# Reordering GpSimd's and ScalarE's work in the attention steps of a cross-attention and mixture-of-experts kernel

## The edit

GpSimd computes the value products of a step ahead of `second_rstd`. Its number of keys is no longer 11 for every tile but 9 to 15. ScalarE makes the first two tiles of a group's `xn2` one step later, in the step in which it makes the last two. The 32 weight scalings lie in steps 3, 4, 5, 7, 8, 9, 11, 12 and 13 instead of 3, 6, 7, 10 and 11; two more of each of steps 7 and 11 stand earlier in the step.

```diff
--- before.py
+++ after.py
@@ -298,10 +298,16 @@
             sem(n) for n in ("cleared", "tokens_set", "token_step", "whose_ready", "kept_psum"))
 
         POOL_SET, EPS_SET = 17, 8
-        SHARES = {3: 4, 6: 8, 7: 6, 10: 8, 11: 6}
-        assert sum(SHARES.values()) == E * FC
+        SHARES = {3: 4, 4: 3, 5: 3, 7: 3, 8: 2, 9: 4, 11: 3, 12: 2, 13: 4}
+        MORE = {7: 2, 11: 2}
+        assert sum(SHARES.values()) + sum(MORE.values()) == E * FC
         AHEAD = 2
-        POOL_KEYS = 11
+        POOL_KEYS = (12, 12, 12, 12, 12, 12, 12, 15, 9, 9, 9, 14, 9, 9)
+
+        def pool_keys(t):
+
+            return POOL_KEYS[t] if t < POOL_TILES else 0
+
         NORM, LOGITS, PLACES = 6, 7, 8
         EARLY_TABLE = EARLY_G * G + 3
         POOL_TILES = NT - 2
@@ -595,8 +601,6 @@
 
                 def step(g, j):
 
-                    if a := group_at(g, j, NORM):
-                        second_rstd(a[0])
                     a = tile_at(g, j, 1)
                     if a and a[0] < POOL_TILES:
                         t, b = a
@@ -605,7 +609,9 @@
                         pool.wait_ge(p_normed, t + 1)
                         if second_on(t):
                             pool.wait_ge(zT_psum, t - 1)
-                        values(pool, t, b, 0, POOL_KEYS).then_inc(pv_pool, 1)
+                        values(pool, t, b, 0, pool_keys(t)).then_inc(pv_pool, 1)
+                    if a := group_at(g, j, NORM):
+                        second_rstd(a[0])
                     for lag in range(PLACES + 1, PLACES + 1 + G):
                         if a := group_at(g, j, lag):
                             to_send = sends(a[0])
@@ -723,10 +729,14 @@
 
                     if a := tile_at(g, j, 1):
                         exponentials(a[0])
+                    if a := group_at(g, j, LOGITS):
+                        normed(a[0], 0, G // 2)
                     if a := tile_at(g, j, 3):
                         residual(a[0])
                         second_mean(a[0])
                         second_squares(a[0])
+                    if g * G + j in MORE:
+                        value_scales(MORE, g * G + j, sum(SHARES.values()))
                     if a := group_at(g, j, LOGITS):
                         normed(a[0], G // 2)
                     if a := tile_at(g, j, 0):
@@ -752,9 +762,7 @@
                             act.wait_ge(s_psum, t - (G - 1))
                         nc.scalar.copy(xnT[:, quarter_of(j, -2), :], bank[0][:, 0:P]).then_inc(xnT_ready, 1)
                     if g * G + j in SHARES:
-                        value_scales(g * G + j)
-                    if a := group_at(g, j, NORM):
-                        normed(a[0], 0, G // 2)
+                        value_scales(SHARES, g * G + j)
                     if a := tile_at(g, j, 2):
                         z_turned(a[0])
                     if a := tile_at(g, j, -3):
@@ -762,13 +770,13 @@
                     if a := group_at(g, j, PLACES):
                         gates_in(a[0])
 
-                def value_scales(now):
+                def value_scales(shares, now, first=0):
 
                     if now == min(SHARES):
                         act.wait_ge(ld_w1, 16)
                         act.wait_ge(sv_ready, 1)
-                    first = sum(SHARES[n] for n in SHARES if n < now)
-                    for c in range(first, first + SHARES[now]):
+                    first += sum(shares[n] for n in shares if n < now)
+                    for c in range(first, first + shares[now]):
                         chunk = w1_sb[:, c * P:c * P + P]
                         nc.scalar.activation(chunk, chunk, ACT.Copy, scale=sv_col[:, c:c + 1]).then_inc(w1_scaled, 1)
 
@@ -1331,8 +1339,9 @@
                     v.tensor_tensor(shifted[:, b, :, :], scores,
                                     neg_max[:, b, :].unsqueeze(2).to_broadcast([P, H, H]), ALU.add).then_inc(s_shifted, 1)
 
-                def value_share(t, first=POOL_KEYS, end=H):
-
+                def value_share(t, first=None, end=H):
+
+                    first = pool_keys(t) if first is None else first
                     dve.wait_ge(p_normed, t + 1)
                     if second_on(t):
                         dve.wait_ge(zT_psum, t - 1)
```

## What the kernel has to compute

```python
# cross attention, 16 heads of 8 values per token
xn = layernorm(x)
Q_, K_, V_ = xn.reshape(.., H, 8) @ Wq + bq, ctx.reshape(.., H, 8) @ Wk + bk, ctx.reshape(.., H, 8) @ Wv + bv
attn = softmax(einsum('blhk,blgk->blhg', Q_, K_) / sqrt(64))
x = x + einsum('blhg,blgv->blhv', attn, V_).reshape(.., 1024) @ Wo + bo
# mixture of experts, top 2 of 8
xb = layernorm(x)
probs = softmax(xb @ router_w); gate, index = top_k(probs, 2)
v = xb @ (wv[index] * sv[index])
y = gelu(xb @ (w[index] * s[index]))
x = x + sum_k gate_k * ((v * y) @ (w1[index] * s1[index]))
```

## Baseline

| | |
|---|---|
| time, median of 3 runs | 240.18 us (238.86 to 240.37) |
| the profiled execution: its time, its span | 240.04 us, 238.3 us |
| TensorE matmuls, busy | 222.9 us (94%) |
| VectorE, busy | 183.3 us (77%) |
| GpSimd, busy | 147.3 us (62%) |
| ScalarE, busy | 130.9 us (55%) |
| GpSimd's value products (L365), 14 of 11 keys | 40.1 us, 2865 ns each |
| ScalarE's weight scalings (L773), 32 | 9.9 us |
| scatters to `routed` (L629), 32 | 36.5 us, 1140 ns each |
| chain that ended last, share by engine | TensorE 55%, VectorE 16%, GpSimd 9%, issue 9% |

### Its profile

How to read it: one execution, slowest core, us unless ns; L and a number is a source line. 1 busy time by engine, 2 the same in 40 slices (tenths; PEclk the granted TensorE clock), 3 DMA queues, 4 the chain that set the end, 5 groups by cost and what they waited for, 6 DMA issues and landing times.

```text
span 238.3 us, 6269 instructions
## 1 busy us (share of the span) xinstructions
PE 222.9 (94%) x1855; PEld 212.7 (89%) x1855; DVE 183.3 (77%) x437; ACT 130.9 (55%) x361; POOL 147.3 (62%) x165
## 2 busy tenths in 40 slices
PE   7998999999799979799799999999999999999995
PEld 6996889999698969698599998988999999999994
DVE  2698979988989998999965866777665655766784
ACT  2405555675876686455587855444555545555430
POOL 6968544564469868897876465756455333697130
PEclk9979999999999999999999999999999999999999
DMA  4989999999910000001231032112333300001726
GB/s 112 299 166 407 363 274 351 376 379 380 367 45 25 14 22 34 25 11 45 55 96 38 22 89 72 47 44 59 90 104 90 90 22 26 21 24 28 259 64 207
DMA packets 25954, 31.25 MB, mean 131 GB/s; under 512 B 2572, under 2 KB 17328, under 8 KB 25794
## 3 DMA queue, kind: packets, MB, share of 16 engines
q1 hardware_dynamic: 20380, 24.63, 33.1%
q0 software_dynamic: 2432, 4.77, 6.3%
q10 hardware_dynamic: 3110, 1.47, 2.1%
HBM read 16.26 MB, written 14.85 MB: 131 GB/s over the span
## 4 chain that ended last, share of the span: by engine, by line
PE 55%; DVE 16%; POOL 9%; issue 9%; DMA 4%; DVEq 3%; ACT 2%; SPq 0%; POOLq 0%; ACTq 0%
PE bank L1146 21%; PE bank L1165 10%; PE bank L1018 7%; POOL routed L629 6%; PE bank L1065 4%; PE bank L952 3%; DVE qk L1298 3%; POOL pv L365 2%; DMA pv<-expert_out 2%; DVEq L1532 2%; PE bank L1130 1%; DVEq L1513 1%; PE bank L1027 1%; PE bank L1073 1%; DVE yo L1534 1%
## 5 line engine op out<-in xcount | busy, mean ns | idle before, releaser
L689 POOL DMA_INDIRECT expert_out<-yo,xs x36 | 37.1, 1030 | 34.8 <-DVE yo L1534 19.2
L365 POOL TENSOR_TENSOR pv<-probs,ctx_sb 128x1408 f32<-128x1408 f32 x14 | 40.1, 2865 | 22.0 <-DVE probs L1349 22.0
L629 POOL DMA_INDIRECT routed<-rows,pos x32 | 36.5, 1140 | 15.8 <-DMA routed<-rows,pos 6.5
L1146 PE MATMUL bank<-xsT,g_tile 128*128 128x128 f32 x312 | 42.0, 278 | 1.5 <-DVE g_tile L1516 1.5
L1165 PE MATMUL bank<-w_sb,hid 128*128 x312 | 41.5, 276 | 0.1
L1146 PE MATMUL bank<-xsT,v_tile 128*128 128x128 f32 x312 | 41.2, 275 | 0.0
L1146 PEld LDWEIGHTS bank<-xsT,g_tile 128*128 128x128 f32 x312 | 37.9, 192 | 3.1 <-DVE g_tile L1516 2.7
L1516 DVE TENSOR_TENSOR g_tile<-g_sb,g_scale 128x512 f32 x39 | 27.1, 696 | 16.6 <-issue 9.7
L1165 PEld LDWEIGHTS bank<-w_sb,hid 128*128 128x128 f32 x312 | 38.0, 192 | 0.4 <-issue 0.4
L1146 PEld LDWEIGHTS bank<-xsT,v_tile 128*128 128x128 f32 x312 | 38.0, 192 | 0.0
L1298 DVE TENSOR_TENSOR qk<-bank,ctx_ig 128x2048 f32<-128x2048 f32 x16 | 36.5, 2284 | 1.9 <-ACT ctx_ig L715 1.5
(11 more groups left out here) (197 smaller groups left out, 327.5 us busy)
## 6 DMA issues: line engine op xcount, KB each, us to landing
routed<-pad_rows SPq DMA_DIRECT2D x4, 2080.0 KB, 20.4
xs<-routed SPq DMA_DIRECT2D x39, 65.0 KB, 1.9
g_sb<-in_L_ffn_w_dram SPq DMA_DIRECT2D x1, 2048.0 KB, 11.3
g_scale<-in_L_ffn_s_dram SPq DMA_DIRECT2D x1, 2048.0 KB, 16.2
v_sb<-in_L_ffn_wv_dram SPq DMA_DIRECT2D x1, 2048.0 KB, 28.3
pv<-expert_out SPq DMA_DIRECT2D x3, 512.0 KB, 4.9
x_sb<-in_x_dram SPq DMA_DIRECT2D x4, 256.0 KB, 5.8
ctx_sb<-in_ctx_dram SPq DMA_DIRECT2D x4, 256.0 KB, 6.2
```

What stands on the lines that cost most here:

```text
L365: return eng.tensor_tensor(pv[:, b, g0:g1, :, :], probs[:, b, :, g0:g1].rearrange("p h g -> p g h").unsqueeze(3).to_broadcast([P, many, H, ...
L629: pool.indirect_dma_start(out=routed[:, :], out_offset=bass.IndirectOffsetOnAxis(ap=pos[:, m % TOP, m // TOP:m // TOP + 1], axis=0), in_=r ...
L689: pool.indirect_dma_start(out=expert_out[:, :], out_offset=bass.IndirectOffsetOnAxis(ap=xs_i[:, t % XB, P:P + 1], axis=0), in_=yo[:, t % X ...
L1146: mm = nc.tensor.matmul(psum[:, n * P:n * P + P], weights[:, c % 2, n * P:n * P + P], xsT[:, c % 2, :], start=True, stop=True)
```

## A guess before measuring

It took attention to decide, with TensorE and VectorE both nearly full there. Late xn2 3.3 us, less 2.0 and 0.3 us gained, made 1.0 us slower, plus a little for GpSimd's lateness: 241.3 us, range 238.4 to 243.8 us.

## Timing with the edit

Change in run time: +3.6%.

The changed kernel takes 248.48 us (median of 10 runs, 247.38 to 249.25) against 239.69 us (238.86 to 240.80, also 10 runs) before: 1.036 times as long, 95% interval 1.033 to 1.038, or 8.8 us more. The profiled execution took 248.69 us, its span is 246.9 us.

What follows compares the result with a forecast made beforehand.

Steps and rivals of the forecast that it cites:

- The attention part decides: Whole kernel: expert products start when attention is over and are TensorE's, which the change leaves alone; no size given.
- The shift comes 2.3 us later: Steps 5, 9, 13: norm's shift behind a value product, xn2 later, value sum waits about 1.1 us each, 3.3 us.
- the third term: Step 13's share of the late-xn2 cost: about 1.1 us, the same as claimed for steps 5 and 9.
- GpSimd's lateness in step 12 adds a little: Step 12: GpSimd being late was to add a little to the 1.0 us slowdown; no size given.
- Steps 6 and 10 give 1.0 us each: Steps 6 and 10: eight scalings no longer ahead of the zT copy; about 1.0 us gained each, 2.0 us.
- Steps 4, 8 and 12 give 0.3 us in all: Steps 4, 8, 12: ScalarE no longer waits 1.15 us for the norm in front of zT; 0.3 us gained in all.
- GpSimd's tail gets 0.3 us shorter: GpSimd's tail: 14 keys once and 9 twice instead of 11 three times; 0.3 us less, hidden behind the rest.
- The rival of the prediction: VectorE absorbs later xn2, zT waits go fully (3.2 us), product order helps: 237.3 us; faster by over 1%: chance 0.17.

## Looking back

### Why the prediction was wrong

The main cause, outright: the new order of the second norm, behind GpSimd's value product and with both halves of xn2 in one step of ScalarE. That order alone, put on the kernel before, makes it 249.48 us against 239.80 us; undone in the change, it brings 248.48 us down to 241.74 us. TensorE turns xn2 in program order ahead of the value sum and the last matmuls of the scores of the same step, so a late norm stops it, and with it VectorE. The two halves of the order were not run apart. The trace divides them: in step 13 TensorE waits 4.18 us for the first half of xn2, which starts 0.03 us after GpSimd's shift, and in each of steps 5, 9 and 13 1.07 us for the second half, which ScalarE makes behind the first half and the residual work.

The prediction said 241.3 us (238.4 to 243.8) and within 1% as likeliest; measured were 248.48 us. By its steps:

- "The attention part decides": the expert part is left alone. Right: the expert part's first product starts 9.1 us later and the span ends 8.6 us later.
- The shift comes 2.3 us later, and TensorE waits about 1.1 us in each of steps 5, 9 and 13, 3.3 us in all. The mechanism is right. The wait for the second half of xn2 is 1.07 us in each of the three, and steps 5 and 9 cost 1.55 and 1.32 us. The step that failed is the third term: step 13 costs 6.53 us instead of 1.1 us. It was sized from step 9, where the first half of xn2 was in time, so a wait for that first half was put at nothing; in step 13 it is 4.18 us. The lateness was sized too small everywhere: it was 3.3 us in steps 4 and 8 (the product there is 3.1 us for 12 keys and 2.4 us for 9, and GpSimd reaches it 0.7 to 0.8 us later than it had reached the norm), but there the first half was still in time. In step 12 the norm of the third group is ready at 108.06 us instead of 100.10 us, 8.0 us later. Of these, 2.6 us are what the steps before had already cost (the maximum of tile 14 starts 2.58 us later). The step's own 5.4 us are 2.4 us for the 9-key product ahead of the norm, 0.3 us by which GpSimd comes later than that, and 2.7 us because two of its small operations take 1.06 and 2.06 us instead of 0.2, held by VectorE's value products. With VectorE's 16-key product moved out of the way the 2.06 us were 0.20 us again. TensorE's waits of 4.18 and 1.07 us and 2.4 us of lower clock, less a wait of 1.45 us for zT (the turned value sum) that the step had before, make 6.2 of the 6.5 us. The prediction's "GpSimd's lateness in step 12 adds a little" stood at the right place and was far too small.
- Left out altogether: the clock. After waits of 4.18 and 1.07 us TensorE's granted clock stood at 0.50, and the 16 matmuls of the value sum took 3.62 us instead of 1.91. With TensorE kept busy through the hole they took 1.91 us again, step 13 was 2.4 us shorter and the kernel took 247.04 us. The Trainium skill, "TensorE: Matmul & The Clock Gate", section "What's actually happening", states that a clock gate passes only half of the pulses, 1.2 GHz, to an idle array; the granted clock of 0.50 in this trace agrees.
- Steps 6 and 10 give 1.0 us each, since the scalings no longer stand ahead of zT. Half right. TensorE's wait of 1.58 us for zT in step 6 is gone, and steps 6 to 8 together gave back 0.94 us. Steps 10 to 12 gave nothing: they cost 0.65 us. In step 12 VectorE's 7-key product met GpSimd's and took 2.59 us, where it takes 1.08 us alone.
- Steps 4, 8 and 12 give 0.3 us in all, since ScalarE no longer waits for the norm in front of zT. With the norm order alone these steps took what they had taken before, within 0.02 us each, so this term was nothing.
- GpSimd's tail gets 0.3 us shorter, hidden behind the rest. The key counts aren't that harmless, though not through GpSimd. With the norm order undone, the kernel with the new key counts and scalings took 241.74 against 239.80 us, 1.9 us more, where the prediction counted a gain of 2.0 us for the scalings. About 1.5 us of it is the clock: TensorE came 1.2 us earlier to its wait for zT, stood 2.83 us instead of 1.45, and its next 16 matmuls took 3.02 us instead of 1.91. With the norm order undone for the third group alone it crossed the same wait of 2.83 us at full clock, and step 13 took 7.32 us instead of 8.84. Whether the key counts or the scalings bring TensorE there early is open.

The rival of the prediction, that VectorE has room to absorb the later xn2 (237.3 us), is refuted by the trace: VectorE stands idle for 2.75, 2.30 and 8.02 us in front of the maxima of steps 5, 9 and 13, since they need matmuls of the scores that TensorE makes behind xn2.

On the small operations that are slow beside VectorE's products the Trainium skill, "SBUF — State Buffer", section "Who interferes with whom", states that a VectorE instruction with two inputs in SBUF contends with a GpSimd instruction that reads SBUF. Both of VectorE's value inputs lie there, and the trace agrees: 2.06 us beside the product, 0.20 us with the product elsewhere. The kernel's other VectorE product, of queries and keys, has one input in PSUM; it ran beside GpSimd's value products at its usual 2.28 us.

### What to carry to other kernels

Before an operation is moved behind another on an engine that "has time", follow its consumer: if an in-order engine has the result queued ahead of other work, the whole lateness is stopped work there. Do the sum for every occurrence of a repeated step: here two of three cost 1.3 to 1.6 us and the third 6.5 us. The trace of the kernel before had shown the difference: GpSimd reached the norm 2.50 us ahead of the step's maximum in step 8 (72.41 and 74.91 us) but 1.46 us ahead in step 12 (98.35 and 99.81 us), and VectorE's 16-key product stood in step 13. And look for two more terms: small GpSimd operations that fall beside VectorE's SBUF products, and matmuls at half clock behind a hole on TensorE.

### What the runs showed of the hardware

- A GpSimd operation on four columns takes 0.20 us alone and 2.06 us when a 2.29 us VectorE product with both inputs in SBUF had started 0.29 us before it; they end within 0.1 us of each other.
- It goes both ways: VectorE's 7-key product takes 1.08 us alone and 2.59 us when a GpSimd product of 2.39 us had started 0.76 us before it.
- TensorE's granted clock stayed at 1.00 over a wait of 1.45 us in the kernel before. It fell to 0.50 after a wait of 2.33 us followed by a short turning and one of 1.07 us, and after one of 4.18 us followed by one of 1.07 us. After a wait of 2.83 us in the same code it fell to 0.50 in one run and stayed at 1.00 in another, which then fell to 0.50 at 120 us, where the last waits were 0.66 and 0.72 us; so the length of one wait alone doesn't tell. Filler matmuls through the hole kept it at 1.00.
- Filler pays only while it ends about when the awaited data is there: 5.5 us of it, which ended 0.9 us after the first half of xn2, gained 1.4 us, and 10.9 us of it, which ended 4.5 us after the second half, lost 4.0 us.
